# Copying the stacked q and k rows of an attention block inside SBUF, with a third stack buffer

## The edit

The q and k parts no longer go through DRAM. The columns of the q and k weights (and the two biases) are permuted when they are split into high and low parts, so that partition d*8+g of `qk[:, kind, hp]` holds feature d of head 2g+hp, and one DMA copies all 128 partitions of it straight to 16 rows of a stack. The three parts of a stack lie interleaved: part n in partitions n, n+4, n+8, ... of a half, so that a part's rows are four partitions apart; the maxima take rows 3 and 7, and the other rows 3+4i of qs are zeros, written by GpSimd. A score matmul contracts 64 rows instead of 48 or 50. SyncE's queue copies the six parts of one half, GpSimd's queue the six of the other. There is a third pair of stack buffers in the place of the weights of experts 6 and 7, whose load therefore waits for the transposed scores of row 2; only row 3's stack waits for a buffer (row 0's), and it first clears the two rows of old maxima with two small copies. The qk tile of the next batch row is written once the stack copies of the row before have landed, where it was once the stores to DRAM had. Hunks that only drop or rename semaphores and the scratch tensor are left out.

```diff
--- before.py
+++ after.py
...
-K_MAX = 3 * DH
-K_SUB = K_MAX + 2
+RS = 4
...
+        late_w01 = 16512 + 6 * KC * 2 * F * 4
...
-        qs = sb("qs", [P, 2, NG, L], F32R)
-        ks = sb("ks", [P, 2, NG, L], F32R)
+        qs = [sb(f"qs{i}", [P, NG, L], F32R) for i in range(2)] + [at("qs2", [P, NG, L], F32R, late_w01)]
+        ks = [sb(f"ks{i}", [P, NG, L], F32R) for i in range(2)] + [at("ks2", [P, NG, L], F32R, late_w01 + 8192)]
...
-        def unloaded(b):
-            return 32 * (b // 2 + 1)
         def landed(b):
-        def stack_part(engine, came, b, rows):
-            p = b % 2
-            if b >= 2:
-                engine.wait_ge(t_ps, NG * (b - 1))
-            for dst, kind, row in rows:
-                if dst is qs:
-                    engine.wait_ge(q_out[p], unloaded(b))
-                else:
-                    engine.wait_ge(k_out[p], unloaded(b))
-                    if b < 2:
-                        engine.wait_ge(ks_ones_ok, 1 + p)
-                for hp in range(2):
-                    r = HR * hp + DH * row
-                    src = scratch[b, kind].rearrange("(g h d) t -> h d g t", g=NG, h=2)[hp]
-                    engine.dma_start(dst[r:r + DH, p, :, :].bitcast(F32), src).then_inc(came[p], 16)
+        def stack_rows(engine, b, hp):
+            if b >= 3:
+                engine.wait_ge(t_ps, NG * (b - 2))
+                for row in range(3, 3 + 2 * RS, RS):
+                    engine.dma_start(qs[b % 3][HR * hp + row:HR * hp + row + 1, :, :].bitcast(F32),
+                                     qs[b % 3][HR * hp + row + 2 * RS:HR * hp + row + 2 * RS + 1, :, :].bitcast(F32)
+                                     ).then_inc(stack_in[hp][b % 2], 16)
+            else:
+                engine.wait_ge(qs_zero_ok, 1 + b)
+                engine.wait_ge(ks_ones_ok, 1 + b)
+            for dst, kind, row in ((qs, 0, 0), (qs, 0, 1), (qs, 1, 2), (ks, 2, 0), (ks, 2, 2), (ks, 3, 1)):
+                engine.wait_ge((qhi_ok, qlo_ok, khi_ok, klo_ok)[kind], b + 1)
+                r = HR * hp + row
+                engine.dma_start(dst[b % 3][r:r + HR - RS + 1:RS, :, :].bitcast(F32),
+                                 qk[:, kind, hp, :].bitcast(F32)).then_inc(stack_in[hp][b % 2], 16)
+        def stacked(b):
+            return 96 * (b // 2 + 1) + (32 if b == 3 else 0)
+        def qk_columns(w, i, m):
+            return w[:, i, :, P * m:P * m + P].rearrange("p k (d g) -> p k d g", g=NG)
+        def qk_features(w, i, m):
+            return w[:, i].rearrange("p k (g m d) -> p k m d g", g=NG, m=2)[:, :, m]
...
-            sp.dma_start(bqk[:, 0, :], bq).then_inc(small_in, 16)
-            sp.dma_start(bqk[:, 1, :], bk).then_inc(small_in, 16)
+            for i, bias in enumerate((bq, bk)):
+                for m in range(2):
+                    sp.dma_start(bqk[:, i, m:m + 1],
+                                 bias.rearrange("(g4 m d) c -> m d c g4", m=2, d=DH)[m],
+                                 allow_slow_non_contiguous=True).then_inc(small_in, 16)
...
-            def unload(b):
-                for i, (ready, done) in enumerate(((qhi_ok, q_out), (qlo_ok, q_out), (khi_ok, k_out), (klo_ok, k_out))):
-                    sp.wait_ge(ready, b + 1)
-                    sp.dma_start(scratch[b, i].rearrange("(m p) t -> p m t", p=P),
-                                 qk[:, i].bitcast(F32)).then_inc(done[b % 2], 16)
             def stack(b):
-                stack_part(sp, stack_in, b, ((qs, 0, 0), (qs, 0, 1), (ks, 2, 0), (ks, 3, 1)))
+                stack_rows(sp, b, 0)
             def maxima(b):
...
-                        r = HR * hp + K_MAX + i
-                        sp.dma_start(qs[r:r + 1, p, :, :].bitcast(F32),
+                        r = HR * hp + RS - 1 + RS * i
+                        sp.dma_start(qs[b % 3][r:r + 1, :, :].bitcast(F32),
             def experts(first, n):
...
-            unload(0)
-            unload(1)
-            unload(2)
+            stack(2)
...
-                    unload(3)
+                    stack(3)
+                if b == B - 1:
+                    sp.wait_ge(t_ps, NG * (B - 1))
-                if b + 2 < B:
-                    stack(b + 2)
...
+            def zero_qs(i):
+                nc.gpsimd.memset(qs[i][:].bitcast(F32), 0.0).then_inc(qs_zero_ok, 1)
             def rsqrt(ln, b):
...
             def stack(b):
-                stack_part(pool, third_in, b, ((qs, 1, 2), (ks, 2, 2)))
+                stack_rows(pool, b, 1)
+            pool.wait_ge(h1n_ok, 1)
+            zero_qs(0)
+            pool.wait_ge(h1n_ok, 2)
+            zero_qs(1)
+            zero_qs(2)
...
+            stack(2)
-            pool.wait_ge(small_in, 80)
+            pool.wait_ge(small_in, 112)
...
-                if b == 1:
-                    stack(2)
+            stack(3)
             def keep_h2(b):
...
-                if b == 0:
-                    stack(3)
...
             def fill_ks(i):
-                nc.scalar.activation(ks[:, i].rearrange("p g t -> p (g t)"), ones8[:, 0:1].broadcast_to([P, NG * L]),
+                nc.scalar.activation(ks[i][:].rearrange("p g t -> p (g t)"), ones8[:, 0:1].broadcast_to([P, NG * L]),
             def modulate(b):
...
             def keep_qk(b):
-                act.wait_ge(small_in, 80)
+                act.wait_ge(small_in, 112)
-                        act.wait_ge(q_out[(b - 1) % 2], unloaded(b - 1))
-                        act.wait_ge(k_out[(b - 1) % 2], unloaded(b - 1))
+                        act.wait_ge(stack_in[0][(b - 1) % 2], stacked(b - 1))
+                        act.wait_ge(stack_in[1][(b - 1) % 2], stacked(b - 1))
...
             def split_weights(i):
-                nc.scalar.activation(whi[:, i], w_raw[:, i], ACT.Copy).then_inc(whi_ok, 1)
+                if i < 2:
+                    for m in range(2):
+                        last = nc.scalar.activation(qk_columns(whi, i, m), qk_features(w_raw, i, m), ACT.Copy)
+                else:
+                    last = nc.scalar.activation(whi[:, i], w_raw[:, i], ACT.Copy)
+                last.then_inc(whi_ok, 1)
...
+            fill_ks(2)
...
             def split_weights(i):
-                nc.vector.tensor_tensor(wlo[:, i], w_raw[:, i], whi[:, i].bitcast(F32), ALU.subtract).then_inc(wsplit_ok, 1)
+                if i < 2:
+                    for m in range(2):
+                        last = nc.vector.tensor_tensor(qk_columns(wlo, i, m), qk_features(w_raw, i, m),
+                                                       qk_columns(whi, i, m).bitcast(F32), ALU.subtract)
+                else:
+                    last = nc.vector.tensor_tensor(wlo[:, i], w_raw[:, i], whi[:, i].bitcast(F32), ALU.subtract)
+                last.then_inc(wsplit_ok, 1)
...
-                    pe.wait_ge(stack_in[p], 2 * landed(b))
-                    pe.wait_ge(third_in[p], landed(b))
+                    pe.wait_ge(stack_in[0][p], stacked(b))
+                    pe.wait_ge(stack_in[1][p], stacked(b))
-                    last = nc.tensor.matmul(ps_s[hp][:, i, :], qs[r:r + K_MAX, p, g, P * qt:P * qt + P],
-                                            ks[r:r + K_MAX, p, g, :], start=True, stop=True)
+                    last = nc.tensor.matmul(ps_s[hp][:, i, :], qs[b % 3][r:r + HR, g, P * qt:P * qt + P],
+                                            ks[b % 3][r:r + HR, g, :], start=True, stop=True)
             def maxima(b):
...
-                                                ks[r:r + K_SUB, p, g, P * kc:P * kc + P],
-                                                qs[r:r + K_SUB, p, g, :], start=True, stop=True)
+                                                ks[b % 3][r:r + HR, g, P * kc:P * kc + P],
+                                                qs[b % 3][r:r + HR, g, :], start=True, stop=True)
             def weighted(b, n):
```

More of the change, by code:

```diff
@@ L203, in adaln_block @@
         acc_d = nc.dram_tensor("mixture_sums", (B * L + P, D), F32, kind="Internal").ap()
-        scratch = nc.dram_tensor("qk_scratch", (B, 4, D, L), F32, kind="Internal").ap()
         mod_d = nc.dram_tensor("mod_scratch", (4, B, D), F32, kind="Internal").ap()
@@ L243, in adaln_block @@
         va_ok = sem("va_ok")
[L244 to L247, removed]
+        stack_in = [[sem(f"stack_in{h}{p}") for p in range(2)] for h in range(2)]
+        qs_zero_ok = sem("qs_zero_ok")
         s_ps = sem("s_ps")
```

## The program it belongs to

```python
sa, ca, ga, sb, cb, gb = modulation(c)                 # ga, gb kept at least 0.25 away from zero
h = layernorm(x) * (1 + ca) + sa
q, k, v = h @ Wq + bq, h @ Wk + bk, h @ Wv + bv        # 16 heads of 16
a = softmax(einsum('blhd,bLhd->bhlL', q, k) / 16)
x = x + ga * (einsum('bhlL,bLhd->blhd', a, v).reshape(b, l, 256) @ Wo + bo)
h = layernorm(x) * (1 + cb) + sb
w, e = top_k(h @ gate_kernel, 2); w = softmax(w)       # 8 experts, each 256 -> 512 -> 256
out = x + gb * sum_of_two(w * ((silu(h @ w0[e]) * (h @ w1[e])) @ wo[e]))
```

## Baseline

| what | value |
|---|---|
| time, median of 3 runs | 342.74 us (341.89 to 347.94) |
| time of the profiled execution | 345.32 us |
| its span | 343.2 us |
| TensorE busy | 260.5 us (76%) |
| VectorE busy | 214.7 us (63%) |
| ScalarE busy | 140.3 us (41%) |
| GpSimd busy | 122.5 us (36%) |
| mean granted TensorE clock of the span | 0.797 |
| share of the chain of waits: DMA, TensorE, VectorE | 35%, 34%, 13% |
| of it, the read of ks from the scratch | 8% |

### Its profile

One profiled execution on the slowest core, in us unless ns is written; L12 is line 12 of the kernel. 1 busy time (PEld: TensorE's weight loads), 2 busy tenths in 40 slices (PEclk: granted clock), 3 DMA queues, 4 the chain that ended last, 5 costly groups with the idle time before them and its releaser, 6 DMA issues.

```text
span 343.2 us, 5265 instructions
## 1 busy us (share of the span) xinstructions
PE 260.5 (76%) x1528; PEld 198.1 (58%) x1529; DVE 214.7 (63%) x471; ACT 140.3 (41%) x210; POOL 122.5 (36%) x124
## 2 busy tenths in 40 slices
PE   8873885965978189678644989899999999999300
PEld 6752664534645066455423767678788888878200
DVE  3875478644685265753565788877777877874142
ACT  5551005341344033415505474456475575572100
POOL 4332100065003400112142317557566566564311
PEclk9995555799585555856965789999999999999955
DMA  7899965599505960025171811342332432432262
GB/s 227 278 207 218 122 144 168 238 337 277 203 2 109 131 224 2 31 66 185 37 242 32 281 28 15 50 64 34 59 53 40 62 47 48 62 46 35 29 179 80
DMA packets 38548, 40.27 MB, mean 117 GB/s; under 512 B 10768, under 2 KB 31904, under 8 KB 38528
## 3 DMA queue, kind: packets, MB, share of 16 engines
q1 hardware_dynamic: 32512, 30.81, 32.5%
q0 software_dynamic: 6016, 9.21, 16.1%
HBM read 29.08 MB, written 10.80 MB: 116 GB/s over the span
## 4 chain that ended last, share of the span: by engine, by line
DMA 35%; PE 34%; DVE 13%; issue 8%; SPq 4%; ACT 3%; POOL 2%; POOLq 0%; DVEq 0%; ACTq 0%
DMA mixture_sums<-ys,ets 20%; PE ps_t L1196 10%; DMA ks<-qk_scratch 8%; PE ps_s L1246 5%; PE ps_pv L1284 4%; PE ps_t L1271 3%; PE ps_s L1483 3%; SPq L334 2%; DVE mx L871 2%; DMA xg<-h_rows,etg 2%; PE ps_w L1196 2%; PE ps_w L1293 2%; DMA w_raw<-L_attn_Wq 1%; DMA acc<-mixture_sums 1%; DMA routed<-info,slot 1%
## 5 line engine op out<-in xcount | busy, mean ns | idle before, releaser
L582 POOL DMA_INDIRECT mixture_sums<-ys,ets x23 | 47.9, 2082 | 42.0 <-DMA mixture_sums<-ys,ets 37.6
L1118 DVE TENSOR_TENSOR elo<-w,ehi 128x1024 fp32r<-128x1024 f32 x46 | 55.9, 1222 | 8.7 <-ACT ehi L745 7.6
L871 DVE TENSOR_REDUCE mx<-ps_s 128x2 f32<-128x512 f32 x64 | 41.2, 685 | 27.0 <-PE ps_s L1246 26.9
L659 ACT ACTIVATE probs<-ps_t 128x1024 f32<-128x1024 f32 x32 | 31.9, 1025 | 45.5 <-PE ps_t L1271 45.2
L745 ACT ACTIVATE ehi<-w 128x1024 fp32r x46 | 46.0, 1056 | 1.0 <-issue 1.0
L1246 PE MATMUL ps_s<-ks,qs 48*128 48x256 f32 x128 | 26.7, 421 | 25.1 <-DMA ks<-qk_scratch 14.0
L1483 PE MATMUL ps_s<-wex,iT 128*128 x184 | 43.8, 381 | 0.9 <-DVE iT L1103 0.9
L1196 PE MATMUL ps_t<-ehi,xhi 128*128 128x512 f32 x92 | 39.5, 429 | 0.0
L1196 PE MATMUL ps_t<-ehi,xlo 128*128 128x512 f32 x92 | 37.5, 408 | 0.0
L1196 PE MATMUL ps_t<-elo,xhi 128*128 128x512 f32 x92 | 37.4, 406 | 0.0
L1246 PEld LDWEIGHTS ps_s<-ks,qs 48*128 48x128 f32 x128 | 19.1, 280 | 30.9 <-DVE mx L871 11.9
(11 more groups left out here) (174 smaller groups left out, 442.1 us busy)
## 6 DMA issues: line engine op xcount, KB each, us to landing
w<-L_ffn_w_kernel SPq DMA_DIRECT2D x16, 512.0 KB, 8.2
qk_scratch<-qk SPq DMA_DIRECT2D x16, 256.0 KB, 4.9
wex<-L_ffn_wo_kernel SPq DMA_DIRECT2D x8, 512.0 KB, 5.5
qs<-qk_scratch SPq DMA_DIRECT2D x16, 128.0 KB, 5.7
ks<-qk_scratch SPq DMA_DIRECT2D x16, 128.0 KB, 8.8
gates<-mod_scratch SPq DMA_DIRECT2D x4, 512.0 KB, 5.7
wmod_sb<-L_wmod SPq DMA_DIRECT2D x3, 512.0 KB, 6.0
mixture_sums<-h2T SPq DMA_DIRECT2D x1, 1152.0 KB, 5.1
```

The costliest lines, as they stand in the source:

```text
L582: nc.gpsimd.indirect_dma_start(out=acc_d, out_offset=bass.IndirectOffsetOnAxis(ap=ets[par][:, TOK:TOK + 1], axis=0), in_=ys[par][:], in_of ...
L659: nc.scalar.activation(probs[:, g % 4], ps_t[g % 2][:], ACT.Exp, scale=1.0 / DH).then_inc(exp_ok, 1)
L871: nc.vector.reduce_max(mx[:, b % 2, qt, NG * hp + 2 * gg:NG * hp + 2 * gg + 2], ps_s[hp][:], AX.X).then_inc(mx_ok, 1)
L1118: nc.vector.tensor_tensor(elo[par][:, k, :], w01[:, bass.ds(e, 1), k, :].rearrange("p e f -> p (e f)"), ehi[par][:, k, :].bitcast(F32), AL ...
```

## Measured

Run time went down by 3.8%.

The changed kernel takes 329.71 us (median of 4 runs), the kernel before 345.34 us beside it. The ratio is 0.9618, with a 95% interval of 0.952 to 0.9717: 3.8% faster, some 13 us. Both medians also count executions that ran slower, at a lower clock; the ratio compares the others, 342.3 and 329.3 us on average, so it gives 13 us and not 15.6. The profiled execution took 328.60 us, with a span of 326.8 us.

A forecast was written before the change was run, and what follows sets the result against it. It took TensorE's path through attention, with its waits for stacks, to set the end: 342.7 - 11.0 (waits) - 2 (clock) + 1.5 (slower start) = 331.2 us; predicted 331 us, between 324 and 340.

The forecast's parts named there:

- TensorE's waits for the stacks of batch rows 2 and 3: Attention, before first score matmuls of rows 2 and 3: idle 3.39 + 7.57 = 11.0 us should go, on the path to the end.
- The third buffer is what removes them: Attention: row 2's stack starts some 20 us ahead of its use, row 3's waits only for row 0's buffer; 11.0 us.
- slow landing: Copies within SBUF land slowly or queue behind experts' weights; rows 0 and 1 each lose 5 us, about 341 us.
- Leaving DRAM out brings little at row 0: Row 0's first score: copies issued by 24 us, landed near 28 to 30, against 30.43.
- the start of attention comes out 1.5 us slower: Start of attention: later q and k give back 1 to 3 us, longer weight split some 0.5; taken as 1.5 slower.
- Without the pause for row 3 a higher clock may give 1 to 3 us: TensorE at and behind row 3's wait: clock 0.50 and 0.62; without the pause 1 to 3 us won, 2 counted.

## Afterwards

### Why the prediction was right, and which of its steps was not

The forecast was 331 us, between 324 and 340; the kernel took 329.71 us. The number owes something to luck: the change contained something the forecast never weighed, the spacing of the rows, and without it the same kernel takes 337.61 us. Its reasoning, step by step:

1. *TensorE's waits for the stacks of batch rows 2 and 3, 3.39 and 7.57 us, go away and lie on the path to the end.* Right. After the change those first scores have no idle time ahead of them. The stretches that held the waits, cut at the same instructions, shrank from 11.55 to 9.32 us and from 36.69 to 27.61, together 11.3 us against 11.0 forecast; 9.1 of it are idle time and 2.2 busy time, which fell with the clock. The forecast reads the wait of 3.39 us as one for a DMA, while the trace names no releaser there. It fits all the same: GpSimd's last two reads for row 2 began to be issued at 76.80 us and landed 6.4 us after their issue (median), so by estimate at 83 to 84 us, and the scores started at 84.04.

2. *The third buffer is what removes them, and nothing else has to change for that to pay.* The first half was right and the second failed: the forecast put at nothing what the early copies cost elsewhere. With the third buffer given to the kernel before, and nothing else, the waits went but the time was 341.89 us, a ratio of 0.9972 (0.9915 to 1.0029). The small copies of row 0's maxima were now issued behind eight reads of row 2's stack on the same queue, and TensorE waited 10.01 us for them instead of 1.07. With those issued first, the wait was 1.71 us and the ratio 0.9873. In that run the two stretches that had held the waits took 9.74 and 27.61 us, 10.9 us less than before, as forecast; but 2.1 us were lost by row 0's first transposed scores and 3.2 in the stretch behind them, which ran at a clock of 0.50 instead of 0.80. Nor does the change do it without the third buffer: 339.13 us, ratio 0.9859, with 3.63 us of the wait for row 3 back.

3. The main cause of the measured 13 us is therefore the third buffer together with rows placed four partitions apart: inside SBUF, the spacing without the third buffer gives 1.4%, the third buffer without the spacing 1.5%, and both together 3.8%. With all of the change but the rows of a part adjacent, the time was 337.61 us, 2.4% more by the ratios (0.9846 against 0.9618). The same 128 KB copies of ks then took 9.4 us from issue to landing on SyncE's queue instead of 4.2, the median of all, and 5.4 instead of 2.5 for row 0's. With spaced rows and the third buffer, but the parts stored to DRAM and read back, the time was 330.02 us, ratio 0.9584 (0.9457 to 0.971), which is the whole gain. The forecast never mentioned the spacing. It did name slow landing as the strongest way to fail, with about 341 us, and adjacent rows came near that: row 0's first score started 4.2 us later, and the time was 337.61 us. The Trainium skill, "SBUF — State Buffer", section "Door 1: The DMA port swizzle", says that a DMA is limited by how many SBUF ports its partitions reach, that four neighbouring partitions share one, and that a step of four reaches the next. By that, 16 adjacent rows reach four ports and 16 rows four apart reach eight, which by an estimate would halve the transfer. The traces agree in direction, with 9.4 and 4.2 us; but a landing time also holds the wait behind other copies, and the same adjacent copies took 6.1 us where the maxima were issued ahead of row 2's stack, so the transfer alone was not measured.

4. *Leaving DRAM out brings little at row 0, and the start of attention comes out 1.5 us slower.* The first half was right. By the two ratios, 0.9618 without DRAM and 0.9584 with it, it brought nothing that shows, although HBM writes fell from 10.80 to 6.60 MB. TensorE's first score of row 0 came 3.1 us sooner than before (27.36 against 30.43). Most of that was given back: VectorE takes no maxima before the next q and k are split, those wait for `qk`, and `qk` is now free only when the copies have landed. The projection of row 2, behind those maxima, started at 36.23 us against 35.76. The second half had the wrong sign: from there to the first transposed scores of row 0 the changed kernel took 18.37 us instead of 20.48, at a clock of 0.69 instead of 0.50, and so these started 1.6 us earlier (54.60 against 56.24).

5. *Without the pause for row 3 a higher clock may give 1 to 3 us; I count 2.* A gain at a higher clock came, but the reason given is not borne out. The stretch after the first transposed scores of row 2 has no wait for a stack in either kernel. With 250 matmuls in both it fell from 41.26 to 36.76 us, at clocks of 0.65 and 0.84: 4.5 us, of which up to 3 may lie in the choice of the profiled executions, as the one of before was 3 us slower than the average of its kernel. Yet with the third buffer over DRAM, adjacent rows and the maxima issued first, the pause was gone too, and the clock stayed where it had been: 0.65 in that stretch, in 40.68 us, and 0.62 in the 27.6 us behind row 3's first score, the same as before, where the changed kernel had 0.76. So the pause did not keep the clock low by itself.

The forecast sum was a gain of 11.5 us; the ratio of the runs side by side gives 13.

What stays open: why the clock is granted higher. Taking the pauses away is not enough. The kernel with the third buffer over DRAM and adjacent rows, maxima issued first, had no wait for rows 2 and 3, and yet clocks of 0.50 and 0.65 in the stretches in which the changed kernel had 0.81 and 0.84; that was 6.3 us of its distance. A rival to the pauses stands untested. Score matmuls over 64 rows instead of 48 or 50 came with the change, and every kernel that had them and the third buffer had the high clock in the stretch after row 2's first transposed scores: 0.84 for the changed kernel, 0.84 for spaced rows over DRAM, 0.84 and 0.81 for adjacent rows inside SBUF. With 64 rows and two buffers it was 0.70, with 48 or 50 rows and three buffers 0.65. No run changed the number of rows alone, and none set the clock by itself.

### What to carry to other kernels

When a transfer into few partitions is slow, look at which partitions they are, and not only at where the bytes come from: with 16 rows spread over 64 partitions at a step of four, the same copies landed in under half the time, and that was worth 2.4% with the third buffer in place. A further buffer lets transfers start earlier, but they then stand ahead of something else in the queue: check what is issued right behind them, and put small copies that an engine waits for first. Take part of a compound change alone before giving it the credit.

### What the runs showed of the hardware

- A 128 KB copy into 16 adjacent partitions took 9.4 us (median, SyncE's queue, ks, inside SBUF) from issue to landing, and 4.2 us into 16 partitions four apart; read from DRAM, 10.0 and 4.5 us between 14 and 66 us. The time holds the wait behind other copies: with the small copies of the maxima issued ahead of row 2's stack, the adjacent ones took 6.1 us.
- 8 KB copies issued behind eight such reads landed 8.61 us after the last of them was issued. Issued ahead of them, they landed within 2.0 us and held TensorE 1.71 us instead of 10.01, with the same four reads on GpSimd's queue. The Trainium skill, "DMA: Bandwidth & Descriptors", section "Queues, rings and completion order", says that each DMA engine takes a queue's descriptors in the order of its ring; the traces agree, with 8.61 us behind the reads and 2.0 ahead of them.
- 250 matmuls, with no wait for a stack in either kernel, ran at a granted clock of 0.65 in the kernel before and 0.84 in the changed one, 41.26 and 36.76 us. Those on the stacks contracted 50 and 48 rows before and 64 after.
